# Graph attention on one core: turning the next unit's probabilities before attending, the softmax shift on ScalarE, an offset moved, and GpSimd's subtraction in two halves

**Trace summary.** The page is one execution under the profiler, slowest core; times in us unless marked ns, Lnnn a source line. Parts: engine busy times, 40 slices in busy tenths (PEclk is TensorE's granted clock), DMA queues, the critical chain, the costliest instruction groups (busy, mean ns, idle before and its releaser), DMA issues.

```text
span 635.2 us, 18349 instructions
## 1 busy us (share of the span) xinstructions
PE 588.3 (93%) x6530; PEld 438.3 (69%) x6530; DVE 561.1 (88%) x1054; ACT 458.1 (72%) x567; POOL 452.7 (71%) x294
## 2 busy tenths in 40 slices
PE   6986999999999999999999999999999999999973
PEld 4453777777776767777777777777777777777762
DVE  4798999999999999999999999999999999999942
ACT  4554787777777787777777787777777877777771
POOL 1125777788778777787778777887787777877771
PEclk9997999999999999999999999999999999999998
DMA  7999999999999999999999999999999999999663
GB/s 181 212 202 208 166 193 166 195 175 180 183 174 176 178 189 172 174 179 188 175 174 183 177 185 171 179 177 185 173 176 181 186 176 171 181 185 177 120 131 61
DMA packets 285249, 111.39 MB, mean 175 GB/s; under 512 B 266800, under 2 KB 275760, under 8 KB 284720
## 3 DMA queue, kind: packets, MB, share of 16 engines
q1 hardware_dynamic: 276448, 77.61, 64.7%
q0 software_dynamic: 8784, 33.56, 33.4%
HBM read 69.73 MB, written 2.10 MB: 113 GB/s over the span
## 4 chain that ended last, share of the span: by engine, by line
PE 51%; DVE 25%; issue 15%; DMA 4%; POOL 2%; DVEq 2%; ACT 1%; POOLq 0%; SPq 0%; ACTq 0%
PE ps L664 20%; DVE rows L497 13%; PE ps L674 11%; PE ps L680 10%; PE ps L681 5%; DVE p_lo L514 4%; DVE mask L484 4%; POOL resid L320 2%; PE ps L709 1%; DMA mask<-in_adj_dram 1%; PE ps L755 1%; DMA x_rows<-in_x_dram 1%; DVE maxes L497 1%; DMA dt_parts<-d_parts 1%; DVE active L524 1%
## 5 line engine op out<-in xcount | busy, mean ns | idle before, releaser
L497 DVE CUSTOM_DVE_ANT_0 rows<-ps,mask 128x1024 f32<-128x1024 f32 x256 | 309.3, 1218 | 29.6 <-PE ps L674 25.5
L385 ACT ACTIVATE rows<-rows,shift,exp_scale 128x2048 f32<-128x2048 f32 x128 | 268.7, 2099 | 1.5 <-DVE shift L509 1.5
L307 POOL TENSOR_TENSOR d_parts<-rows,d_parts 128x2048 f16<-128x2048 f32 x64 | 262.5, 4101 | 1.8
L391 ACT CAST p_hi<-ps 128x1024 f16<-128x1024 f32 x128 | 129.5, 1012 | 142.1 <-PE ps L674 142.1
L664 PE MATMUL ps<-k_split,q_hi 128*128 128x512 f16 x512 | 154.4, 383 | 21.8 <-DVE maxes L497 21.1
L302 POOL CAST d_parts<-rows 128x2048 f16<-128x2048 f32 x64 | 121.0, 1891 | 61.9 <-ACT rows L385 61.9
L514 DVE TENSOR_TENSOR p_lo<-ps,p_hi 128x1024 f16<-128x1024 f32 x128 | 155.9, 1218 | 9.2 <-ACT p_hi L391 9.2
L664 PE MATMUL ps<-k_split,q_lo 128*128 128x512 f16 x512 | 153.2, 381 | 0.0
L674 PE MATMUL ps<-ident,rows 128*128 128x128 f32 x1024 | 137.5, 278 | 6.9 <-DVE p_lo L514 2.6
L674 PEld LDWEIGHTS ps<-ident,rows 128*128 128x128 f32 x1024 | 112.1, 141 | 23.5 <-DVE p_lo L514 16.5
L680 PE MATMUL ps<-v_split,dt_parts 128*128 128x128 f16 x1024 | 103.8, 220 | 1.5 <-DMA dt_parts<-d_parts 1.5
(11 more groups left out here) (65 smaller groups left out, 411.0 us busy)
## 6 DMA issues: line engine op xcount, KB each, us to landing
x_cols<-in_adj_dram POOLq DMA_DIRECT2D x58, 512.0 KB, 6.7
mask<-in_adj_dram POOLq DMA_DIRECT2D x3, 1024.0 KB, 9.5
x_rows<-in_x_dram SPq DMA_DIRECT2D x4, 512.0 KB, 5.9
out_dram<-normed SPq DMA_DIRECT2D x32, 64.0 KB, 5.8
q_hi<-dt_parts SPq DMA_DIRECT2D x4, 256.0 KB, 11.9
q_lo<-dt_parts SPq DMA_DIRECT2D x4, 256.0 KB, 13.6
dt_parts<-d_parts SPq DMA_TRANSPOSE x64, 8.6
q_hi<-dt_parts SPq DMA_DIRECT2D x4, 192.0 KB, 5.0
```

What stands on the lines that cost most here:

```text
L307: nc.gpsimd.tensor_tensor(d_parts[:, h, 1, :], rows[:, h, SEND_COLS], d_parts[:, h, 0, :], ALU.subtract)\
L385: nc.scalar.activation(rows[:, h, c], rows[:, h, c], ACT.Exp, bias=shift[:, h:h + 1], scale=exp_scale[:, :], accum_out=sums[:, par, h, par ...
L391: nc.scalar.copy(p_hi[:, s % 4, :], turned_probs).then_inc(hi_ready, 1)
L497: nc.vector.tensor_tensor_reduce(out=rows[:, h, c], in0=wide_scores(par), in1=mask[:, tile_par, c], scale=1.0, scalar=2 * MASKED, op0=ALU. ...
```

**Starting point.**

| what | value |
|---|---|
| time, median of 3 runs | 638.15 us (637.47 to 638.71) |
| the profiled execution: time, span | 636.88 us, 635.2 us |
| PE busy | 588.3 us (93%) |
| DVE busy | 561.1 us (88%) |
| ACT busy | 458.1 us (72%) |
| POOL busy | 452.7 us (71%) |
| granted TensorE clock, mean | 0.99 |
| mask_max on DVE (L497), 256 times | 309.3 us busy, 1218 ns each; idle before 29.6 us, of which 25.5 us ended by PE's transposes (L674) |
| casts on ACT (L391), 128 times | 129.5 us busy; idle before 142.1 us, ended by PE's transposes (L674) |

**Task.**

```python
# x: (4096, 128) f32, adj: (4096, 4096) i32, HEADS = 2, DH = DV = 64, SCALE = DH ** -0.5
def _L0_gnn_ref(x, adj, Wq, Wk, Wv, weightr, weightd, bias):
    q = (x @ Wq).reshape(N, HEADS, DH)
    k = (x @ Wk).reshape(N, HEADS, DH)
    v = (x @ Wv).reshape(N, HEADS, DV)
    scores = jnp.einsum('nhd,mhd->hnm', q * SCALE, k)
    scores = jnp.where(adj[None, :, :] > 0, scores, NEG_INF)
    attn = jax.nn.softmax(scores, axis=-1)
    sat = jnp.einsum('hnm,mhd->nhd', attn, v).reshape(N, V_DIM)
    out = jnp.concatenate([sat[:SIZE_U] @ weightr, sat[SIZE_U:] @ weightd], axis=0)
    out = out + bias
    return jax.nn.leaky_relu(out, negative_slope=0.01)
x = _layernorm(x + _L0_gnn_ref(x, adj, Wq, Wk, Wv, weightr, weightd, bias), axis=-1)
```

**Patch.** TensorE transposes the first 1024 columns of the next unit before it attends to the first 1024 columns of this one (before, after it). The shift is made by ScalarE, at the head of its slot, and no longer by VectorE at the end of the slot before. VectorE's `offset_of` moves from between `take(1)` and `take(2)` to behind `take(3)`. GpSimd's subtraction is done in two instructions of 1024 columns, and the load of the adjacency is issued between them (before: ahead of the whole subtraction).

```diff
-            def lower_send(unit, h, tile):
-
-                wait_apart(pool, send_hi_ready, unit + 1)
-                nc.gpsimd.tensor_tensor(d_parts[:, h, 1, :], rows[:, h, SEND_COLS], d_parts[:, h, 0, :], ALU.subtract)\
-                  .then_inc(send_lo_ready, 1)
+            def lower_send(unit, h, part):
+
+                if part == 0:
+                    wait_apart(pool, send_hi_ready, unit + 1)
+                c = slice(part * HALF // 2, (part + 1) * HALF // 2)
+                sub = nc.gpsimd.tensor_tensor(d_parts[:, h, 1, c], rows[:, h, SEND_COLS][:, c], d_parts[:, h, 0, c],
+                                              ALU.subtract)
+                if part == 1:
+                    sub.then_inc(send_lo_ready, 1)
...
                     if not (last and k == 3):
                         upper_send(unit + 1, 1 - h, tile + h)
+                        lower_send(unit + 1, 1 - h, 0)
                     if h == 0 and not (first and r == 0) and not last:
                         load_adj(tile + 2, 1)
                     elif h == 1 and not (last or (isinstance(p, int) and p == PAIRS - 2 and r == 1)):
                         load_adj(tile + 3, 0)
                     if not (last and k == 3):
-                        lower_send(unit + 1, 1 - h, tile + h)
+                        lower_send(unit + 1, 1 - h, 1)
...
         def _(act):
+            def shift_of(unit, h):
+
+                act.wait_ge(tops_ready, unit + 1)
+                nc.scalar.activation(shift[:, h:h + 1], top[:, h:h + 1], ACT.Copy, bias=LIFT, scale=neg_scale[:, :])\
+                  .then_inc(shifts_ready, 1)
+
...
                     more = not (last and k == 3)
+                    if more:
+                        shift_of(unit + 1, 1 - h)
                     upper_turn(2 * unit, 2 * k)
...
-            def shift_of(unit, h):
-
-                wait_apart(dve, tops_ready, unit + 1)
-                nc.vector.tensor_scalar(shift[:, h:h + 1], top[:, h:h + 1], neg_scale[:, :], LIFT, ALU.mult, ALU.add)\
-                  .then_inc(shifts_ready, 1)
...
                     take(1)
-                    if h == 1 and not first:
-                        offset_of(tile - 2, r)
                     take(2)
...
                     if h == 0 and not first:
                         mean_variance(tile - 2, r)
+                    elif h == 1 and not first:
+                        offset_of(tile - 2, r)
                     if not end:
                         top_of(unit + 2, h)
                     if h == 0 and not first:
                         add_eps(tile - 2, r)
-                    if not end:
-                        shift_of(unit + 2, h)
...
                     if not (last and k >= 1):
                         score(g + WIDE, 0, 1 - h, tile + 1 + h, ORDER[0])
-                    attend_turned(2 * unit, 2 * k, unit, tile, h)
                     if not (last and k == 3):
                         turn(2 * unit + 2, 2 * k + 2, unit + 1, 1 - h)
+                    attend_turned(2 * unit, 2 * k, unit, tile, h)
```

More of the change, by code:

```diff
@@ L346, in _ @@
             lower_send(0, 0, 0)
+            lower_send(0, 0, 1)
             def pair(p, last):
@@ L437, in _ @@
                 elif n in exp_at:
+                    if exp_at[n] == 1:
+                        shift_of(0, 0)
                     exps(0, 0, 0, exp_at[n])
@@ L601, in _ @@
                         top_of(0, 0)
-                        shift_of(0, 0)
             top_of(1, 1)
-            shift_of(1, 1)
             for part in range(2):
```

**Effect.** Change in run time: -0.76%.

The changed kernel takes 632.87 us (631.03 to 634.23, four runs) against 638.30 us of the kernel before, measured beside it (four runs): ratio 0.9924, 95% interval 0.9904 to 0.9945. It is faster, by 5.4 us, and not by the 18 us of the forecast. The profiled execution took 631.03 us, with a span of 629.4 us and a mean granted clock of 0.993.

The account below looks back on a forecast made before the run. PE (96.2 us busy in 100) and DVE (92.4) bound the kernel together. About 0.5 us per slot, 31 us over 62 slots, cut by PE's ceiling to 20 to 25 and by new waits to 18: 620 us, range 610 to 635.

Parts of the forecast that it names:

- two savings that run side by side: At a slot's start: the shift leaving DVE, about 0.3 us per slot, and PE's transposes going earlier, 0.3 to 0.4 us.
- a gain at both slot starts of a tile: Between slots, DVE's first take starts earlier in either slot, about 0.5 us per slot over 62 slots.
- The transposes can't go ahead by the whole of the blocks' time, 0.3 to 0.4 us are left of it.: PE's transposes pass eight attending blocks but also need the exponentials, last record ending at 319.20; 0.3 to 0.4 us remain.
- DVE's first take could start at about 320.3 in place of 320.95.: Between two slots, without the shift and with earlier transposes, DVE's first take starts at about 320.3, not 320.95.
- About 0.35 us at the other slot as well, together 0.5 us per slot, 31 us.: At the other slot, with its smaller wait, take starts 0.35 us earlier; about 0.5 us per slot, 31 us over 62.
- PE's ceiling cuts it to 20 to 25 us, and new waits take a few more.: PE, busy 96.2 us in 100, limits 31 us to 20 to 25; waits for exponentials and ACT's cast take a few.
- The subtraction in halves and the moved offset are off the path.: POOL's subtraction halves and the moved offset are off the path, as POOL is idle a fifth of the time.
- The rival named: ACT's shift precedes the cast, PE's attending work waits behind a turn: 0.05 us net loss per slot, 641 us; slower 0.11.

**Why the prediction was wrong.**

The forecast was 620 us, in a range of 610 to 635, and faster; the kernel took 632.87 us. The direction and the range held, the size did not: 18 us were forecast and 5.4 measured.

**The main cause.** The forecast added two savings that run side by side, and it counted a gain at both slot starts of a tile, of which only one is on the path: 1.0 us per tile was forecast, 0.37 us was won there, and 0.16 us was lost again on TensorE.

A tile is two slots, 17.98 us in the kernel before. Its path runs like this: the second turn of its second slot, ScalarE's cast of it, the exponentials, the first turn of the next tile, that tile's first and second maximum; and from there to the second turn of the second slot again, 8.6 us, TensorE does nearly unbroken work (it stands still for 0.3 to 0.4 us of it). Three measurements show where the gain went.

- Between the two slots of a tile, VectorE's time is worth nothing. With the shift of head 0, half of all shifts, put back on VectorE, the first maximum of the second slot came 0.18 us later after the top, and the tile took 17.779 us with it and without it (the kernel 631.24 us, the changed one 632.87).
- At the start of a tile the turn could move ahead by only 0.269 us of the roughly 0.69 us of the attending blocks that it passed, since the exponentials now end 0.13 us before it. With the exponentials in two pieces, and the turn waiting for the first alone, the changed kernel fell by 10.6 us to 622.26 us, while the same edit in the kernel before, where the turn came 0.4 us after the exponentials, gave nothing (637.90 us for 637.01).
- TensorE's new order itself made the 8.6 us longer by 0.156 us per tile.

**Step by step.**

- "The transposes can't go ahead by the whole of the blocks' time, 0.3 to 0.4 us are left of it." Right in mechanism, a little too large: 0.269 us, as the exponentials' last record ends 0.13 us ahead of the turn and not at its start. TensorE stands there for 10.2 us in all, by the page of the profile. The exponentials stand behind the cast in ScalarE's order, and the cast itself waits for the tile's last turn: turn at 311.58, cast at 312.73, exponentials at 313.63. The Trainium skill, "TensorE: Matmul & The Clock Gate", in its section on the array as 16 sub-arrays, calls ScalarE's and VectorE's queues strict FIFO; the trace agrees.
- "DVE's first take could start at about 320.3 in place of 320.95." This step failed: it adds the shift's 0.3 us to the turn's 0.35 us, and the first maximum waits for both the turn and VectorE's own row, so that only the later of the two counts. In the timeline read for this it was the turn: it ended at 320.67, and the maximum began 0.28 us behind it, so that a turn earlier by 0.27 us makes the maximum earlier by 0.27 us, however early VectorE is ready. With TensorE's order put back and the rest of the change kept, the kernel took 633.43 us for 637.01, and the tile lost 0.108 us: 0.23 us at every second tile, where VectorE's loop jump stood behind the shift (turn to first maximum 1.584 us before, 1.355 after), and nothing at the others, where the turn came last with or without the shift (1.353 us both times). What that run shows is the shift together with the moved offset and the subtraction in halves; these were not run apart.
- "About 0.35 us at the other slot as well, together 0.5 us per slot, 31 us." This step failed most: at the other slot nothing is won, and of 1.0 us per tile 0.37 us were real before TensorE's own loss.
- "PE's ceiling cuts it to 20 to 25 us, and new waits take a few more." The ceiling did not cut it: 622.26 us was reached with more work on ScalarE and GpSimd and the same on TensorE. Missing was instead that the order itself makes TensorE slower. With the order alone the stretch in which TensorE is full grew from 8.593 to 8.750 us, which gave back 4.9 us over 31 tiles. Half of it is the four small f32 matmuls that now follow f16 attending blocks in place of the f32 turn: put back behind the turn they took 276 ns each for 296, the stretch 8.669 us for 8.749, and the kernel 628.37 us. The rows place most of the other 0.08 us where the turn and the attending block have changed places (0.05 us behind a score, 0.02 us behind the turn); no run tried that.
- "The subtraction in halves and the moved offset are off the path." For the offset this is not quite so. It stood ahead of a maximum of the row that came last at every second tile, and with it moved into a gap of VectorE ahead of the top, the top starts 0.12 us earlier after the tile's last turn (4.88 us for 5.00). By an estimate from these rows the shift's removal would have covered those tiles alone. For the halves nothing contradicts it: GpSimd, at 83.4 us busy in 100, ends no wait of VectorE's maxima in the changed kernel. Neither was tried alone.
- The rival named was that ready attending work held behind a waiting turn makes the kernel slower, 641 us. The wait is real, 0.26 us per tile, but it falls into time that the turn had won, and the balance stays positive: -0.087 us per tile with the order alone (635.24 us for 637.01).

Per tile, in all: -0.269 (the turn, by the exponentials' limit), -0.096 (VectorE's row of shift and loop jump, with the offset), +0.156 (TensorE's order), together about -0.2 us, times 31 about 6 us.

**What to carry to other kernels.**

When two engines are both over 90% busy, cut one period into stretches, row start to row start, and ask of each which instruction ended last; a saving counts only in stretches that its engine ends, and here one slot start in two, or one in four for the shift, was such a place. When an instruction is moved earlier, look up each of its waits: it can move only up to the one that ends next, and here the exponentials left 0.27 us of 0.69. Where an instruction waits for two things, take the larger of the two new times and don't add the savings. Then split the producer, so that the consumer waits only for the part that it reads: that was worth more (10.6 us) than the whole change (5.4 us), and without the earlier turn it was worth nothing.

**What the runs showed of the hardware that was not expected.**

TensorE's f32 matmuls on a 128x128 f32 weight cost more behind f16 attending blocks than behind f32 transposes: 296 ns for 276 in the mean of 128, or, from the first of the four to the score or the attending block behind them, 0.53 us for 0.45. The Trainium skill, "TensorE: Matmul & The Clock Gate", section on weight-path perf modes, says that the fast weight load applies to full weights that are not FP32; the trace agrees in that these f32 loads took 192 ns each and the f16 ones 98.

GpSimd's `pow` on one column took 563 ns in the kernel before and 937 ns in the changed one, with nothing of it edited. In the kernel before it ended (313.44 and 0.56 us) ahead of VectorE's bf16 mask instruction (314.40), and in the changed one the mask begins inside it, as the timelines of GpSimd and VectorE after show:

```profile
310.27 1.04 POOL L330 TENSOR_TENSOR rstd<-moments,power 128x1 f32<-128x1 f32 x1
```

```profile
310.59 0.68 DVE L500 TENSOR_SCALAR mask<-x_cols 128x2048 bf16<-128x2048 bf16 x1
```

With head 0's shift back on VectorE the mask came at 310.37 and `pow` at 309.86, ended before it, and took 0.56 us again (587 ns in the mean of all). The Trainium skill, "GPSIMD Engine Reference", section on key points, has GpSimd sharing its SBUF interfaces with VectorE, in contention with VectorE's instructions in a 2-port mode; these rows agree with that, without showing which mode the mask instruction ran in. It cost no time here: the tile took 17.779 us with either length.
